# Hashed attention: key heads and query scores one section closer to the bucket sums, row normalisation on ScalarE, query maxima over two banks

**Profiler page.** The page is one execution under the profiler, slowest core; times in us unless marked ns, Lnnn a source line. Parts: engine busy times, 40 slices in busy tenths (PEclk is TensorE's granted clock), DMA queues, the critical chain, the costliest instruction groups (busy, mean ns, idle before and its releaser), DMA issues. The chain is left out here.

```text
span 2340.5 us, 50041 instructions
## 1 busy us (share of the span) xinstructions
PE 2054.1 (88%) x20550; PEld 1634.5 (70%) x20550; DVE 1419.3 (61%) x3461; ACT 814.7 (35%) x1312; POOL 732.8 (31%) x939
## 2 busy tenths in 40 slices
PE   6888887899997999997999989796888877779998
PEld 4656565788885677776888877674666665458887
DVE  5555554555555455545777767647999999343443
ACT  1333333322221333343222222242354444255553
POOL 2445435111102122213767613222444444100000
PEclk8999999899998999997999998897799998779999
DMA  4000000000001000001111000000000000000000
GB/s 120 2 2 2 2 2 2 1 1 1 1 1 55 2 2 2 2 2 37 37 37 37 19 27 24 1 1 1 2 2 2 2 2 2 2 1 5 10 10 14
DMA packets 16993, 27.71 MB, mean 12 GB/s; under 512 B 3056, under 2 KB 12795, under 8 KB 15742
## 3 DMA queue, kind: packets, MB, share of 16 engines
q1 hardware_dynamic: 16766, 24.51, 3.2%
HBM read 22.41 MB, written 2.10 MB: 10 GB/s over the span
## 5 line engine op out<-in xcount | busy, mean ns | idle before, releaser
L1048 DVE TENSOR_REDUCE a_smax<-bank 128x2 f32<-128x320 f32 (+2 forms) x512 | 232.4, 517 | 195.3 <-PE bank L786 195.1
L427 DVE TENSOR_TENSOR m_hid<-m_silu,bank 128x512 f32<-128x512 f32 x256 | 175.7, 687 | 219.4 <-PE bank L251 159.9
L322 ACT ACTIVATE m_silu<-bank 128x512 f32<-128x512 f32 x256 | 152.9, 597 | 440.7 <-PE bank L251 440.6
L260 PEld LDWEIGHTS bank<-wide,m_hid 128*128 128x128 f32 x2048 | 265.9, 191 | 25.9 <-DVE m_hid L427 7.5
L260 PE MATMUL bank<-wide,m_hid 128*128 128x128 f32 x2048 | 272.0, 276 | 5.6 <-DVE m_hid L427 5.6
L945 ACT ACTIVATE a_prob<-bank 128x768 f32<-128x768 f32 (+1 forms) x256 | 179.8, 754 | 272.0 <-PE bank L821 272.0
L249 PE MATMUL bank<-m_x_hi,m_w_hi 128*128 128x512 f32 x512 | 225.7, 441 | 1.1 <-DVE m_w_lo L409 1.1
L251 PE MATMUL bank<-m_x_hi,m_w_lo 128*128 128x512 f32 x512 | 203.9, 398 | 0.0
L250 PE MATMUL bank<-m_x_lo,m_w_hi 128*128 128x512 f32 x512 | 202.1, 395 | 0.0
L1271 POOL TENSOR_TENSOR a_corner<-a_corner,a_csum 128x1024 f32<-128x1024 f32 x64 | 123.6, 1932 | 234.2 <-DVE a_csum L1680 234.2
L815 PE MATMUL bank<-a_qf,a_kz 32*128 32x160 f32 (+2 forms) x2048 | 128.4, 340 | 33.5 <-DVE a_smax L1048 26.5
(11 more groups left out here) (402 smaller groups left out, 4375.2 us busy)
## 6 DMA issues: line engine op xcount, KB each, us to landing
wide<-in_m_w SPq DMA_DIRECT2D x6, 1024.0 KB, 7.3
fold_wst<-in_f_up SPq DMA_DIRECT2D x9, 512.0 KB, 4.0
fold_wst<-in_f_down SPq DMA_DIRECT2D x9, 512.0 KB, 4.9
x_tok<-in_x SPq DMA_DIRECT2D x4, 512.0 KB, 6.0
wide<-in_f_h SPq DMA_DIRECT2D x2, 1024.0 KB, 7.4
out<-x_tok SPq DMA_DIRECT2D x8, 256.0 KB, 2.3
wide<-in_f_w SPq DMA_DIRECT2D x3, 256.0 KB, 3.2
w_l_wqkv<-in_l_wqkv SPq DMA_DIRECT2D x2, 192.0 KB
```

The source lines that it names most:

```text
L260: last = pe.matmul(bank[:, DOWN + nth % 2, t * P:(t + 1) * P], hid[:, k % 2, t * P:(t + 1) * P], w2[:, f, :], start=(f % FT == 0 and t == ...
L322: act.activation(silu[:, k % 2, :], bank[:, UP1 + k % 2, :], ACT.Silu).then_inc(silu_done, 1)
L427: dve.tensor_tensor(hid[:, k % 2, :], silu[:, k % 2, :], bank[:, UP3 + k % 2, :], ALU.mult).then_inc(hid_done, 1)
L1048: last = dve.tensor_reduce(smax[:, s, qt, h:h + 5:4], bank[:, b:b + 2, c:c + keys], AX_X, ALU.max)
```

**Timings so far.**

| | us |
|---|---|
| median of the timed runs | 2340.15 |
| the profiled execution: its own time | 2342.27 |
| the profiled execution: span of the trace | 2340.5 |
| query maxima of the hashed stage, L1696, first and last start | 1660.0 and 2041.4 |
| PE busy, whole span | 2054.1 (88%) |
| VectorE (DVE) busy, whole span | 1419.3 (61%) |
| ScalarE (ACT) busy, whole span | 814.7 (35%) |
| GpSimd (POOL) busy, whole span | 732.8 (31%) |

**Task.**

```python
projK = jnp.einsum('bhtd,dp->bhtp', K, planes_T).reshape(Bx, H, Tx, l_tables, k_bits)
logitsK = jnp.einsum('bhtlk,kr->bhtlr', jnp.tanh(projK) / scale, protos_T)
probsK = jax.nn.softmax(logitsK, axis=-1).reshape(Bx, H, Tx, s)   # 8 tables x 16 corners = 128
bucket_K = jnp.einsum('bhts,bhtd->bhsd', probsK, K)
bucket_V = jnp.einsum('bhts,bhtd->bhsd', probsK, V)
scores = jnp.einsum('bhtd,bhsd->bhts', Q, bucket_K) / jnp.sqrt(jnp.float32(dim))
attn = jax.nn.softmax(scores, axis=-1)
out = jnp.einsum('bhts,bhsd->bhtd', attn, bucket_V)
return out.transpose(0, 2, 1, 3).reshape(Bx, Tx, D) @ Wo.T + bo
# the caller: x = _layernorm(x + attention(x, ...), axis=-1)
```

**Modification.** The lead of the units, hashes, keys and values over the queries is one section less, so that the loop has one section fewer. Bucket sums and the key heads of sequence n + 1 are both made in section n, up to step 3, just ahead of its queries in section n + 1. Each engine's list is reordered for it. The normalisation of a group's rows is made by ScalarE as scale times x plus offset, for which GpSimd makes the offset in two more small operations. The query maxima are taken over two banks by one operation, with the layout of `smax` changed to suit.

```diff
-    sections = [(n, step) for n in range(-4, SEQS + 5) for step in range(4)]
+    sections = [(n, step) for n in range(-3, SEQS + 5) for step in range(4)]
-    hash_at = lambda n, step: n + 4 if step == 2 and is_seq(n + 4) else None
-    kv_at = lambda n, step: group_at(n + 4) if step == (3 if n == -4 else 0) else None
-    FILL = 12
+    hash_at = lambda n, step: n + 3 if step == 2 and is_seq(n + 3) else None
+    kv_at = lambda n, step: group_at(n + 3) if step == (3 if n == -3 else 0) else None
+    FILL = 8
-    unit_at = lambda n, step: 4 * (n + 3) + step if is_seq(n + 3) else None
+    unit_at = lambda n, step: 4 * (n + 2) + step if is_seq(n + 2) else None
...
 GpSimd
-                    pool.tensor_tensor(core.var_eps[:], core.meanvar[:, :, 1], core.eps[:], ALU.add).then_inc(norm_eps, 1)
+                    pool.tensor_tensor(core.var_eps[:], core.meanvar[:, :, 1], core.eps[:], ALU.add)
+                    pool.tensor_scalar(minus_mean[:], core.meanvar[:, :, 0], -1.0, None, ALU.mult).then_inc(norm_eps, 1)
                     pool.wait_ge(norm_eps, g + 1)
-                    pool.tensor_tensor(core.rstd[:], core.var_eps[:], core.minus_half[:], ALU.pow).then_inc(norm_rstd, 1)
+                    pool.tensor_tensor(core.rstd[:], core.var_eps[:], core.minus_half[:], ALU.pow).then_inc(norm_root_made, 1)
+                    pool.wait_ge(norm_root_made, g + 1)
+                    pool.tensor_tensor(offset[:], minus_mean[:], core.rstd[:], ALU.mult).then_inc(norm_rstd, 1)
                 for n, step in sections:
                     if unit_last(n, step) is not None:
                         weigh_corners(unit_last(n, step))
-                    if step == 0 and is_seq(n + 1):
+                    if step == 3 and is_seq(n + 1):
                         key_heads(n + 1)
 TensorE
                     if unit is not None:
                         logits(unit)
+                    if step == 3 and is_seq(n - 2):
+                        turn_att(n - 2)
+                    if step == 0 and is_seq(n - 2):
+                        weigh(n - 2)
                     if query_at(n, step):
                         query_scores(*query_at(n, step))
                     if keys_at(n, step):
                         key_scores(*keys_at(n, step))
-                    if step == 0 and is_seq(n + 1):
-                        turn_keys(n + 1)
-                    if step == 3 and is_seq(n - 2):
-                        turn_att(n - 2)
-                    if step == 0 and is_seq(n - 2):
-                        weigh(n - 2)
+                    if step == 3 and is_seq(n + 1):
+                        turn_sums(n + 1)
...
-                    if step in (1, 2) and is_seq(n + 2):
-                        sum_buckets(n + 2, step - 1)
-                    if step == 3 and is_seq(n + 2):
-                        turn_sums(n + 2)
+                    if step in (1, 2) and is_seq(n + 1):
+                        sum_buckets(n + 1, step - 1)
...
+                    if step == 3 and is_seq(n + 1):
+                        turn_keys(n + 1)
 ScalarE (sums_copy moved in the same way; keys_copy from step 0 to the end of step 3)
+                def norm(g):
+                    act.wait_ge(norm_stats, g + 1)
+                    act.wait_ge(norm_rstd, g + 1)
+                    for t in range(TILES):
+                        last = act.activation(core.x_tok[:, g * TILES + t, :], core.acc[:, t, :], ACT.Identity,
+                                              bias=offset[:, t:t + 1], scale=core.rstd[:, t:t + 1])
+                    last.then_inc(norm_done, 1)
 VectorE
-                def maxima(n, part, b):
-                    h, s = QUADS[2 * part][b], n % 2
-                    dve.wait_ge(q_made, 8 * n + 4 * part + b + 1)
-                    dve.tensor_reduce(smax[:, s, :, h:h + 2].rearrange("p t e -> p e t"),
-                                      bank[:, b, :].rearrange("p (e t k) -> p e t k", e=2, t=2), AX_X, ALU.max).then_inc(maxed, 1)
+                def maxima(n, part, half):
+                    dve.wait_ge(q_made, 8 * n + 4 * part + 2 * half + 2)
+                    dve.tensor_reduce(smax[:, n % 2, 2 * half:2 * half + 2, part ^ half].rearrange("p r e t -> p r (e t)"),
+                                      bank[:, 2 * half:2 * half + 2, :].rearrange("p r (e k) -> p r e k", k=P),
+                                      AX_X, ALU.max).then_inc(maxed, 1)
-                def norm(g):
...
                     if unit_at(n, step) is not None:
                         corner_max(unit_at(n, step))
+                    if step == 3 and is_seq(n + 1):
+                        buckets_out(n + 1)
                     if query_at(n, step):
-                        for b in range(4):
-                            maxima(*query_at(n, step), b)
+                        for half in range(2):
+                            maxima(*query_at(n, step), half)
...
                     if unit_last(n, step) is not None:
                         corner_sums(unit_last(n, step))
...
-                    if step == 3 and is_seq(n + 2):
-                        buckets_out(n + 2)
...
-                    if (n, step - 1) in output_at:
-                        norm(output_at[n, step - 1])
```

More of the change, by code:

```diff
@@ L1172, in lsh_attention @@
             entries.append((("k",) + keys_at(n, step), range(4)))
-        if step == 0 and is_seq(n + 1):
-            misc.append(("keys", n + 1))
         if step == 3 and is_seq(n - 2):
@@ L1180, in lsh_attention @@
             misc.append(("o", n - 2))
-        if step == 3 and is_seq(n + 2):
-            misc.append(("sums", n + 2))
+        if step == 3 and is_seq(n + 1):
+            misc.append(("sums", n + 1))
+            misc.append(("keys", n + 1))
         if kv_at(n, step) is not None:
@@ L1219, in lsh_attention @@
         dve_step, pre, pre_pe, pre_mask, pre_act = sem("dve_step"), sem("pre"), sem("pre_pe"), sem("pre_mask"), sem("pre_act")
+        norm_root_made = sem("norm_root_made")
+        minus_mean = sb("minus_mean", [P, TILES])
+        offset = sb("offset", [P, TILES])
         wqs = sb("wqs", [P, P])
@@ L1242, in lsh_attention @@
         prob = sb("prob", [P, PROBS, 4, 2, SEQ])
-        smax = sb("smax", [P, 2, 2, H])
+        smax = sb("smax", [P, 2, 4, 2, 2, 2])
         mneg = sb("mneg", [P, 2, 4, 32])
@@ L1315, in vacated @@
                     if kind == "q":
-                        pe.wait_ge(maxed, 8 * n + 4 * part + b + 1)
+                        pe.wait_ge(maxed, 4 * n + 2 * part + b // 2 + 1)
                     elif kind == "k":
@@ L1385, in sum_buckets @@
                             pe.wait_ge(kv_out_v, g + 1)
-                        if seq >= 4:
-                            pe.wait_ge(o_out, seq - 3)
+                        if seq >= 3:
+                            pe.wait_ge(o_out, seq - 2)
                         if seq:
@@ L1453, in weigh @@
                     pe.wait_ge(bucket_out, n + 1)
-                    pe.wait_ge(sums_out, min(n + 4, SEQS))
+                    pe.wait_ge(sums_out, min(n + 3, SEQS))
                     if n:
@@ L1499, in _ @@
                 for n, step in sections:
-                    if (n, step) == (-4, 3):
+                    if (n, step) == (-3, 3):
                         pe.matmul(bank[:, O_BANK, :], mneg[:, 0].rearrange("p j h -> p (j h)"), wkp[:], start=True, stop=True)
@@ L1608, in _ @@
                         weighed_out(n - 2)
-                    if step == 0 and is_seq(n + 1):
-                        keys_copy(n + 1)
                     if step == 3 and is_seq(n - 2):
@@ L1620, in _ @@
                         shift_copy(n - 1)
-                    if step == 2 and is_seq(n + 2):
-                        sums_copy(n + 2)
+                    if step == 2 and is_seq(n + 1):
+                        sums_copy(n + 1)
                     if kv_at(n, step) is not None:
@@ L1628, in _ @@
                         hash_tanh(hash_at(n, step))
+                    if (n, step - 1) in output_at:
+                        norm(output_at[n, step - 1])
                     if (n, step) in turn_at:
                         store(turn_at[n, step])
+                    if step == 3 and is_seq(n + 1):
+                        keys_copy(n + 1)
             @block.vector
@@ L1691, in buckets_out @@
                                     sums[:, :, DH:2 * DH].rearrange("p (b e) d -> p b e d", e=2)).then_inc(bucket_out, 1)
-                def maxima(n, part, b):
-                    h, s = QUADS[2 * part][b], n % 2
-                    dve.wait_ge(q_made, 8 * n + 4 * part + b + 1)
-                    dve.tensor_reduce(smax[:, s, :, h:h + 2].rearrange("p t e -> p e t"),
-                                      bank[:, b, :].rearrange("p (e t k) -> p e t k", e=2, t=2), AX_X, ALU.max).then_inc(maxed, 1)
+                def maxima(n, part, half):
[3 more added lines that the diff above has]
+                                      AX_X, ALU.max).then_inc(maxed, 1)
```

(4 more changed lines are left out.)

**After the run.** New time over old: 1.0188, so slower.

The changed kernel takes 2385.67 us (median of four runs, 2378.93 to 2388.89) against 2340.64 us before in the same measurement. The ratio is 1.0188, with a 95% interval of 1.0171 to 1.0204: some 44 us slower. The forecast was 2350 us, at most 2366 us.

The account below looks back on a forecast made before the run. VectorE was taken to set the pace in the hashed stage while units and sequences overlap. A 45 us wait less about 33 us of gains gave +12, less 2 to 3 us in the tail, about +10: 2350 us, range 2326 to 2366.

Parts of the forecast that it names:

- the two-bank maxima: Query maxima on VectorE: two over 1024 columns replace four over 512, saving perhaps 0.15 us a pass, 4 to 5 us.
- the new wait: VectorE before the query maxima: 7.5 us chain against 4.2 us work, about 3.2 us in 14 sequences, 45 us added.
- The normalisation off VectorE: Hashed stage: five of eight normalisations save about 13.5 us in the full stretch; with the tail's three, some 18 us.
- a shorter chain in the run-out: Tail after the units: ScalarE shortens the normalisation in the chain, taking off another 2 to 3 us.
- One section fewer without units: Hashed stage's loop: one section fewer runs without units; such a section leaves VectorE idle for about 11 us.
- The other side: VectorE's wait shrinks to about 1 us a sequence through overlap or existing idle time: about 2319 us; chance faster 0.28.

**Why the direction was right and the size wrong.**

The main cause of the measured loss is one new wait of VectorE, the pacing engine of the stage. The change puts the end of the bucket sums, the key turn, the key heads and the query scores into one step, with the key heads behind a weighing on GpSimd. In each of 14 full sections (those in which the corner units of one sequence and the queries of another both run) VectorE then waits 3.3 to 4.2 us for the query scores, 53 us in all, where before it waited 0.1 us a section. With the key heads ahead of the weighing, and nothing else altered, the kernel took 2350.6 us instead of 2385.7, which is 1.0029 instead of 1.0188 of the kernel before. With the copy of the turned keys moved up as well it took 2332.0 us (0.9949). With the old lead and only the two smaller edits, the normalisation on ScalarE and the two-bank maxima, it took 2329.7 us (0.9939), so the shortened lead in the order chosen for it costs 58 us.

The forecast had this wait and the direction right. What failed is three terms of its sum: the wait for the logits, which it left out and which grew by 12 us; the gain of the normalisation and the maxima, put at 25 us where 16 came; and the size of the new wait, put at 45 us where 53 came.

- **The new wait: the mechanism right, the size 8 us short.** The forecast read it from the lists: weighing, key heads and scores, 7.5 us, against 4.2 us of VectorE work, 3.2 us in each of 14 sections, 45 us. The changed kernel has that chain (corner sums at 1874.42, weighing at 1876.29, heads at 1878.20, scores at 1880.65, query maxima at 1881.86: 7.44 us) and in four of the 14 sections a wait of 3.29 to 3.34 us. In the others it is longer, 4.0 us on average, which makes 8 us more in all. In the timeline at 1909.93 the same query scores take 1.90 us, not 1.17, with the granted clock at 0.58 of full speed (a mix of the 1.2 and 2.4 GHz levels) after TensorE had been idle for 2.52 us. GpSimd does not take ready key heads ahead of a weighing that stands first in its list: in the kernel before, the turned keys were copied by 1888.03, GpSimd stood idle for 5.32 us until it could weigh at 1891.58, and it began the heads at 1893.49. The Trainium skill, page "PSUM — Partial Sum Buffer", section "Engine vs sequencer instructions", says that the queues of ScalarE, VectorE and GpSimd are strictly first in, first out. The order in this trace agrees with it.
- **What the sum left out: the logits.** The forecast counted the wait for query scores alone. The wait for logits rose from 0.8 to 1.7 us a section, 12 us over 14. Nearly 9 us of it lie in the five full sections that normalise a group, 1.66 to 1.80 us each, at a place where the kernel before had the normalisation and no wait. The hashes stand ahead of these logits on TensorE; they took 1.99 us at full clock in the kernel before and 3.41 us in the changed one at 1896, where the granted clock is 0.58 and TensorE had waited 2.65 us for the first two-bank maximum to release its bank. Taking the maxima bank by bank lowered the logits waits to 1.2 us a section, putting the normalisation back on VectorE to 0.9 us.
- **The normalisation off VectorE: over-priced.** The forecast took 18 us off VectorE, the two-bank maxima 4 to 5 us, and a shorter chain in the run-out another 2 to 3: about 25 us. VectorE's work in a full section fell by 1.15 us, 16 us over fourteen. With these edits alone the kernel gained 14 us: 12 us in thirteen full sections and 1.7 us in the run-out, where the forecast had put about 7. In the changed kernel the freed time was worth nothing: with the normalisation back on VectorE the kernel took 2375.1 us (1.0141 of the kernel before), with the five sections concerned no longer than without it. The freed 2.7 us stood where the next logits were not ready.
- **One section fewer without units: near.** The forecast gave 11 us. The lead-in, up to the first query maxima, fell by 15.8 us without its new first wait, and the run-out, behind the full sections, by 18.6, against one more full section of 25.5 us: 9 us. What the normalisations of the run-out gave is in these 9 us too.
- **The sum.** Forecast +10 us. The wait adds 8, the logits 12, the normalisation and maxima 9, the section 2, and 3 us lie ahead of the stage in code that is the same: +44, against the 44 to 45 us measured.
- **The other side** was that hand-overs or idle time that is there anyway would absorb the wait to 1 us. Nothing absorbed it: VectorE had 1.4 us of idle time a full section before and 5.9 after. The wait rather drew others with it: at 3.8 us a section the logits wait was 1.67 us, at 1.6 us (key heads ahead of the weighing) 1.55 us, and at 0.6 us (the copy earlier as well) 1.26 us.

**What to carry to other kernels.**

Before a pipeline is shortened by a stage, lay the chain that now falls inside one step (here copy, turn, copy, heads, scores) beside the pacing engine's own work in that step, with what stands ahead of each link in its engine's list. If a link stands behind work that nobody waits for soon, swap them first: two reorderings turned 1.9% slower into 0.5% faster here. Work taken off the pacing engine only counts if what it does next is ready; read that from the idle time behind the place before pricing it.

**What the runs showed of the hardware.**

The four row normalisations of a group on VectorE are dear only where GpSimd works beside them. In the changed kernel with the normalisation put back they take 2.69 us together in a full section. In its run-out the timeline of VectorE has:

```profile
2058.12 1.11 DVE L1731 TENSOR_SCALAR x_tok<-acc,meanvar,rstd 128x128 f32<-128x128 f32 x4
```

In the full section they start at 1890.69, and GpSimd weighs corners from 1890.86 for 1.93 us; at 2058.12 it does not run beside them. One of the operations in the full section took 2.0 us, the median of the four is 0.33 us. At 2090.10 the four took 1.98 us, with a GpSimd operation of 1.26 us from 2089.97. The Trainium skill, page "SBUF — State Buffer", section "Who interferes with whom", says that VectorE's `tensor_scalar` can enter a mode that needs the port pair shared with GpSimd, and that the later of the two then waits until the other is through. By that rule, the trace agrees as far as it goes: the excess, 1.58 us beside a weighing of 1.93 us and 0.87 us beside the operation of 1.26 us, is each time somewhat under the GpSimd operation. By this reading 1.6 of the 2.7 us that the move to ScalarE took off VectorE were this blocking; ScalarE needs 1.64 us for the four.

The 0.58 clock does not follow from the idle time alone. With the two smaller edits only, the hashes also came after 2.65 us of idle time, and took 1.99 us in one section, at full clock, and 3.66 us in another, at a granted clock of 0.54.
